# Attention value products of four heads in six pieces over six units instead of four, with their copy, transposition and normalisation placed later

## The chip, the cores and the metric

The kernel runs on one core of a Trainium2 chip. The metric is the device time of one execution in microseconds (us); three executions were timed. The engines are TensorE (PE, with its weight loads shown apart as PEld), VectorE (DVE), ScalarE (ACT), GpSimd (POOL) and SyncE (SP), which here issues most DMAs. Each engine works through its own list of instructions in order and waits on semaphores for the others.

## The reference, cut to what matters

The program is a stack of two transformer-like layers over 8 sequences ("batches") of 512 tokens with 128 features. The change touches the first part alone, a causal attention with 16 heads of 8 features and an added term in the denominator:

```python
sim = jnp.einsum('bhid,bhjd->bhij', q, k) / math.sqrt(hd)
causal_mask = jnp.triu(jnp.ones((n, n), dtype=bool), k=1)
sim = jnp.where(causal_mask, neg, sim)
exp_sim = jnp.exp(sim - jnp.max(sim, axis=-1, keepdims=True))
denom = jnp.sum(exp_sim, axis=-1, keepdims=True) + jnp.exp(denom_bias)
out = jnp.einsum('bhij,bhjd->bhid', exp_sim / denom, v)
...
return out @ Wo.T + bo
```

After it come a residual with layer norm, a mixture of experts with two experts per token, a low-rank mixer, and a second layer of experts with balanced assignment.

## The kernel before

The attention takes the first 455 us or so of 1107. It runs in eight passes, called `step(b, ...)` on every engine. In pass b the kernel does two things side by side: it takes the row maxima of the scores of batch b+1, and it computes the exponentials and value products of batch b. The 16 heads are worked on in four "quads" (q = 0 to 3) of four heads, and each quad in ten "units" (k = 0 to 9). A unit is one PSUM bank (128 x 512 in f32) of scores: units 0 to 3 hold the first key block of each head against all 512 queries, units 4 to 7 the second and the fourth, units 8 and 9 the third of two heads each.

In each unit PE writes one bank of masked scores for the maxima (`sa_unit`, lines 599 and 600, two banks in turn), then one bank of transposed scores (`st_unit`, line 623, two other banks in turn), then whatever else is placed in that unit. DVE reduces the first bank to maxima (`maxima`, lines 1338 to 1344) and ACT exponentiates the second (line 1005). With two banks each, PE can run at most two units ahead of DVE and of ACT. POOL zeroes what the causal mask drops (line 1171).

The value products `pv` (line 650) of a quad are done while the next quad's scores run, in units 0 to 3: first the first key block (512 queries wide), then the second (384), the fourth (128) and the third (256). Each is four f32 matmuls, one per head, that write 32 partitions each of `bank[4]`, so that the value sums and the sum of exponentials (a column of ones in `Vaug`) land together. ACT copies the bank to SBUF (`o_copy`, line 985), PE transposes the copy into the bank `bC` or `bA` (`tokens_first`, line 659), and DVE adds the extra term, takes the reciprocal and multiplies (`normalize`, parts 0 to 2, lines 1370, 1373, 1376).

What else stands in a pass, by unit, and is named below:

- PE: the projection of q and k of batch b+2 (`project_qk`, lines 582 and 583) in quad 1, unit 1, which needs that batch's transposed input (`xT`); the projection of v in quad 1, unit 8; the output projection of batch b-1 (line 677) in quad 1, unit 9; the transposition of the normed result of batch b-1 (`x1_transpose`, line 683) in quad 3, unit 0.
- DVE: the residual and layer norm of batch b-1 (`attention_norm`, lines 1384 to 1407) in quad 2, its last two parts, which write `Xb`, in units 8 and 9; the choice of experts for batch b-1 (`choose`) in quad 3, units 4 to 9; their slots (`positions`, ending with line 1482) in quad 0 of the next pass.
- SP: after the last transposed scores of pass b-1 it spreads half of the stored q and k over the partitions for batch b+1 (line 439, twelve DMAs), loads the residual's tokens, stores the normed rows, and then loads `xT` for batch b+2 (line 410).

PE, ACT, DVE and POOL have part of the passes in a hardware loop, so that the program names each line once for several passes. The lines that set the places before are these:

```python
if q >= 1 and k < 4: pv(b, buf, q - 1, k)                  # PE
if q == 2 and k == 6: ... tokens_first(b, 1, bC)           # PE; 7 in quad 1, 6 in quad 3
if k == 4 and q >= 1: o_copy(b, q - 1)                     # ACT
if q >= 1 and k >= 7: normalize(b, q - 1, bC, k - 7)       # DVE
```

Of the kernel before, what the change touches and what calls it, by code (L numbers as in the profile page):

```python
# [5 lines left out]
def sequence_stack_kernel(nc, I, out):  # L6
# [45 lines left out]
    with ctx:  # L52
# [526 lines left out]
        def _(pe):  # L579
# [57 lines left out]
            def pv(n, buf, q, part):  # L637

                if part != 2:
                    pe.wait_ge(exps_ready, UB * n + UNITS * q + (4, 8, 8, UNITS)[part])  # L640
                    pe.wait_ge(later_dropped, 3 * (QUADS * n + q) + (1, 2, 2, 3)[part])
                if part == 0 and not (isinstance(n, int) and n == 0 and q == 0):
                    pe.wait_ge(sums_copied, QUADS * n + q)
                pr = PR[:, q % 2]
                u = (0, 1, 3, 2)[part]
                w = S - u * P
                for j in range(4):
                    src = {0: pr[:, j, 0:w], 1: pr[:, 4 + j, 0:w], 3: pr[:, 4 + j, 3 * P:4 * P],
                           2: pr[:, 8 + j // 2, (j % 2) * 2 * P:(j % 2 + 1) * 2 * P]}[u]
                    last = mm(bank[4][32 * j:32 * j + 32, u * P:S], Vaug[buf][:, u, 4 * q + j, :], src,  # L650
                              start=(u == 0), stop=(u == 2))
                if part == 3:
                    last.then_inc(sums_ready, 1)
# [69 lines left out]
            def step(b, buf, prev=True, nxt=True, before=True):  # L723
                o = 1 - buf
                for q in range(QUADS):
# [4 lines left out]
                    for k in range(UNITS):  # L730
# [3 lines left out]
                        if q == 0 and k < 4 and prev:  # L734
                            pv(b - 1, o, 3, k)
                        if q >= 1 and k < 4:
                            pv(b, buf, q - 1, k)
# [23 lines left out]
                        if q == 1 and k == 7:  # L761
# [8 lines left out]
                        if q == 2 and k == 6:  # L770
# [8 lines left out]
                        if q == 3 and k == 6:  # L779
# [11 lines left out]
            for part in range(4):  # L791
                pv(7, 1, 3, part)
# [161 lines left out]
        def _(act):  # L954
# [42 lines left out]
            def step(b, buf, prev=True, nxt=True):  # L997
                o = 1 - buf
                for q in range(QUADS):
                    for k in range(UNITS):  # L1000
# [5 lines left out]
                        if q == 0 and k == 5 and prev:  # L1006
                            o_copy(b - 1, 3)
# [4 lines left out]
                        if k == 4 and q >= 1:  # L1012
# [273 lines left out]
        def _(dve):  # L1286
# [222 lines left out]
            def step(b, buf, prev=True, nxt=True, before=True):  # L1509

                o = 1 - buf
                for q in range(QUADS):
                    for k in range(UNITS):
                        if nxt:
                            maxima(b + 1, q, k)
                        if q == 0:
                            if prev and k < 4:
# [10 lines left out]
                        if q >= 1 and k >= 7:  # L1528
                            normalize(b, q - 1, bC, k - 7)
# [25 lines left out]
            for part in range(6):  # L1555
                positions(6, 0, part)
            for part in range(3):
# [362 lines left out]
```

## Time and profile before

| | us |
|---|---|
| three executions timed | 1110.38, 1108.34, 1104.93 (median 1108.34) |
| profiled execution: span from its first to its last instruction | 1106.7 |
| PE busy / DVE busy | 713.4 (64%) / 691.8 (63%) |
| ACT busy / POOL busy | 375.2 (34%) / 384.4 (35%) |
| mean granted clock of TensorE, share of full speed | 0.779 |

The page gives no other time of the profiled execution than its span; it lies inside the three times. Busy shares are means over stages with different limits. The matmuls are pipelined: the distance between the starts of two of them says more than the duration in the row, which contains the way through the array. A row of a timeline can merge several instructions ("x8").

### The profile page before, as it was taken

The numbers are of one execution on the slowest core, as the hardware profiler recorded it, in microseconds if no ns is written. First come the engines' busy times: TensorE is split into PE (matmuls) and PEld (weight loads), VectorE is DVE, ScalarE is ACT, GpSimd is POOL, SyncE is SP. The second block draws the span as 40 slices with busy tenths as digits, with TensorE's granted clock in tenths as the row PEclk, the third lists the DMA queues.
The fourth block names the chain that finished last, engine by engine and source line by source line (L and its number), as shares of the span: only waits on it lengthen the run. The fifth ranks groups of instructions, "written<-read, shape, count | busy, mean of one in ns | idle before, by whom it ended". The sixth has DMA issues, their size and how long they took to land.

```text
span 1106.7 us, 18677 instructions
## 1 busy us (share of the span) xinstructions
PE 713.4 (64%) x4933; PEld 434.3 (39%) x4966; DVE 691.8 (63%) x2362; ACT 375.2 (34%) x863; POOL 384.4 (35%) x501
## 2 busy tenths in 40 slices
PE   2637998989989998618999942545353232225982
PEld 1223444445445443308999941222121010113661
DVE  5545777778777874462333316888873888882423
ACT  2004665656656666405666630001010000001420
POOL 5001342545535465630000037766420000005675
PEclk7567999999999999858999985555655555556987
DMA  7751434343443432131222221122105000002120
GB/s 165 146 84 48 66 66 69 79 73 67 97 75 80 77 84 61 46 97 51 65 63 66 66 69 56 58 77 63 55 20 196 0 1 0 0 0 73 56 70 31
DMA packets 77421, 72.38 MB, mean 65 GB/s; under 512 B 15136, under 2 KB 67744, under 8 KB 77056
## 3 DMA queue, kind: packets, MB, share of 16 engines
q1 hardware_dynamic: 67440, 52.25, 21.0%
q0 software_dynamic: 6656, 14.69, 4.5%
q10 hardware_dynamic: 3264, 4.74, 1.9%
q8 instruction: 25, 0.41, 0.2%
q14 instruction: 36, 0.29, 0.1%
HBM read 46.21 MB, written 25.43 MB: 65 GB/s over the span
## 4 chain that ended last, share of the span: by engine, by line
PE 35%; DVE 27%; POOL 11%; issue 9%; DMA 8%; SPq 7%; ACT 1%; POOLq 0%; DVEq 0%
PE bank L827 6%; PE bank L818 6%; DVE arena L1747 4%; PE bank L650 4%; DMA arena<-in_xT 4%; SPq L439 3%; PE bank L599 3%; PE bank L893 3%; POOL out_x L1282 2%; DVE arena L1658 2%; PE bank L623 2%; POOL arena L1225 2%; SPq L420 2%; POOL arena L1268 2%; DVE arena L1648 1%
## 5 line engine op out<-in xcount | busy, mean ns | idle before, releaser
L1005 ACT ACTIVATE arena<-bank 128x512 f32<-128x512 f32 x320 | 187.8, 598 | 168.3 <-PE bank L623 136.3
L599 PE MATMUL bank<-arena 96*128 96x384 bf16 (+3 forms) x512 | 144.7, 323 | 60.7 <-DMA arena<-k_dram 22.9
L1338 DVE TENSOR_REDUCE M<-bank 128x1 f32<-128x512 f32 x128 | 87.4, 688 | 98.6 <-PE bank L600 94.2
L1171 POOL TENSOR_SCALAR_AFFINE_SELECT arena<-arena 128x512 f32<-128x512 f32 (+1 forms) x160 | 83.8, 545 | 146.0 <-ACT arena L1005 145.7
L1225 POOL DMA_INDIRECT arena<-ys_dram,posb x64 | 63.1, 986 | 177.8 <-DMA ys_dram<-arena 159.9
L623 PE MATMUL bank<-arena 128*128 128x128 bf16 (+3 forms) x480 | 110.7, 297 | 3.2 <-ACT arena L1005 2.9
L599 PEld LDWEIGHTS bank<-arena 96*128 96x128 bf16 x512 | 51.9, 101 | 148.3 <-issue 62.8
L600 PE MATMUL bank<-mask_a,identb 128*128 128x128 bf16 x512 | 102.2, 231 | 0.0
L650 PE MATMUL bank<-arena,Vaug 128*32 128x512 f32 (+3 forms) x1024 | 96.2, 450 | 5.6 <-ACT arena L1005 1.4
L1061 ACT ACTIVATE arena<-bank,arena 128x128 f32<-128x128 f32 x288 | 82.3, 368 | 47.9 <-PE bank L818 47.8
L1268 POOL DMA_INDIRECT arena<-xn_dram,arena x32 | 31.1, 971 | 179.2 <-DVE arena L1846 170.2
L1340 DVE TENSOR_REDUCE M<-bank 128x1 f32<-128x384 f32 x128 | 70.0, 547 | 15.3 <-PE bank L600 14.8
L827 PE MATMUL bank<-w,arena 128*128 x576 | 79.2, 281 | 0.4 <-DVE arena L1617 0.4
L818 PE MATMUL bank<-arena 128*128 128x128 f32 x576 | 79.4, 282 | 0.0
L901 PE MATMUL bank<-way,arena 128*128 128x16 bf16 x77 | 15.1, 196 | 96.4 <-DVE arena L1747 96.4
L1157 POOL DMA_INDIRECT xs_dram<-Xb,posb x64 | 62.8, 981 | 27.6 <-issue 15.6
L818 PEld LDWEIGHTS bank<-arena 128*128 128x128 f32 x576 | 71.6, 195 | 1.3
L827 PEld LDWEIGHTS bank<-w,arena 128*128 128x128 f32 x576 | 70.6, 193 | 3.0 <-issue 0.8
L1611 DVE COPY arena<-w 128x644 f32 x72 | 35.7, 496 | 50.9 <-DVE arena L1617 43.1
L1109 ACT ACTIVATE arena<-bank 128x512 f32<-128x512 f32 x8 | 4.7, 593 | 180.6 <-PE bank L929 180.6
L865 PE MATMUL bank<-uc,arena 65*128 65x128 f32 x64 | 16.6, 441 | 65.3 <-DVE arena L1675 65.3
L901 PEld LDWEIGHTS bank<-way,arena 128*128 128x128 bf16 x77 | 8.1, 105 | 123.2 <-DVE arena L1747 123.2
(249 smaller groups left out, 1412.6 us busy)
## 6 DMA issues: line engine op xcount, KB each, us to landing
arena<-q_dram SPq DMA_DIRECT2D x108, 64.0 KB
arena<-k_dram SPq DMA_DIRECT2D x108, 64.0 KB
arena<-xs_dram SPq DMA_DIRECT2D x72, 64.0 KB, 1.8
ys_dram<-arena SPq DMA_DIRECT2D x72, 64.0 KB, 1.6
xn_dram<-arena SPq DMA_DIRECT2D x8, 512.0 KB, 2.9
q_dram<-arena SPq DMA_DIRECT2D x27, 128.0 KB, 1.7
k_dram<-arena SPq DMA_DIRECT2D x27, 128.0 KB, 1.8
arena<-in_xT SPq DMA_DIRECT2D x9, 256.0 KB, 8.3
```

What stands on the lines that cost most here:

```text
L599: mm(bk[:, cols:cols + w], QP[buf][0:MROW, h, t * P:(t + 1) * P], KP[buf][0:MROW, h, 0:w], start=True, stop=False)
L600: return mm(bk[:, cols + w - P:cols + w], identb[:], mask_a[:], start=False, stop=True)
L623: return mm(bk[:, cols:cols + w], KP[buf][:, h, t * P:(t + 1) * P], QP[buf][:, h, t * P:S], start=True, stop=True)
L650: last = mm(bank[4][32 * j:32 * j + 32, u * P:S], Vaug[buf][:, u, 4 * q + j, :], src, start=(u == 0), stop=(u == 2))
L818: last = mm(bank[buf][:, f * P:(f + 1) * P], own[ring][:, f * P:(f + 1) * P], XST[buf], start=True, stop=True)
L827: last = mm(bank[2 + buf][:, 0:D], HT[buf][:, f * P:(f + 1) * P], w2[:, bass.ds(e, 1), f, :].rearrange("p o d -> p (o d)"), start=(f == 0) ...
L1005: A(PR[:, q % 2, k, :], bank[2 + u % 2][:], ACT.Exp, scale=SCALE).then_inc(exps_ready, 1)
L1061: last = A(HT[buf][:, f * P:(f + 1) * P], bank[buf][:, f * P:(f + 1) * P], ACT.Gelu_apprx_tanh, bias=own[ring][:, F + f:F + f + 1])
L1171: last = g.affine_select(out=x, in_=x, compare_op=ALU.is_ge, fill=0.0, base=0, pattern=[[0, int(x.shape[1])], [1, P]], channel_multiplier=-1)
L1225: g.indirect_dma_start(Y[b % 2][i][:, t, :], None, ys_dram, bass.IndirectOffsetOnAxis(ap=posb[b % 2][:, t, i:i + 1], axis=0)).then_inc(row ...
L1338: last = v.tensor_reduce(M[:, 3, h:h + 1], bk[:], AX.X, ALU.max)
L1340: v.tensor_reduce(M[:, 2, h:h + 1], bk[:, 0:3 * P], AX.X, ALU.max)
```

## The change

The value products of a quad are cut into six pieces and done in units 0 to 5 of the next quad: the first key block in two halves of 256 queries, the second in two of 192, then the fourth (128) and the third (256). The same columns are computed from the same data. The copy of the sums moves on ACT from unit 4 to unit 6 (5 to 6 in quad 0), the transposition on PE to unit 8 (from 7 in quad 1, from 6 in quads 2 and 3), and the normalisation on DVE from units 7 to 9 of the same quad to units 0 to 2 of the next one, in quad 0 of the next pass for the third quad. The fourth quad's normalisation stays where it was. In the last pass the third quad's is written out behind the slots of batch 6.

```diff
+            PV_PIECES = ((0, 0, 256), (0, 256, 512), (1, 0, 192), (1, 192, 384), (3, 0, 128), (2, 0, 256))
+            def pv(n, buf, q, piece):
+                u, lo, hi = PV_PIECES[piece]
+                if piece in (0, 2, 5):
+                    pe.wait_ge(exps_ready, UB * n + UNITS * q + {0: 4, 2: 8, 5: UNITS}[piece])
+                    pe.wait_ge(later_dropped, 3 * (QUADS * n + q) + {0: 1, 2: 2, 5: 3}[piece])
...
-                    last = mm(bank[4][32 * j:32 * j + 32, u * P:S], Vaug[buf][:, u, 4 * q + j, :], src,
-                              start=(u == 0), stop=(u == 2))
-                if part == 3:
+                    last = mm(bank[4][32 * j:32 * j + 32, u * P + lo:u * P + hi], Vaug[buf][:, u, 4 * q + j, :], src[:, lo:hi],
+                              start=(piece == 0), stop=(piece == 5), skip_group_check=True)
+                if piece == 5:
                     last.then_inc(sums_ready, 1)
...
-                        if q >= 1 and k < 4:
+                        if q >= 1 and k < 6:
                             pv(b, buf, q - 1, k)
...
-                        if q == 1 and k == 7:
+                        if q == 1 and k == 8:
...
-                        if q == 2 and k == 6:
+                        if q == 2 and k == 8:
...
-                        if q == 3 and k == 6:
+                        if q == 3 and k == 8:
...
-                        if k == 4 and q >= 1:
+                        if k == 6 and q >= 1:
                             o_copy(b, q - 1)
...
+                            if prev and k < 3:
+                                normalize(b - 1, 2, bC, k)
...
-                        if q >= 1 and k >= 7:
-                            normalize(b, q - 1, bC, k - 7)
+                        if q >= 2 and k < 3:
+                            normalize(b, q - 2, bC, k)
...
+            for part in range(3):
+                normalize(7, 2, bC, part)
+            dve.wait_ge(quad_normalized, QUADS * B - 1)
```

Two places in the order of instructions, before and of the changed kernel. In the changed kernel line numbers are one higher from `pv` on. On PE, quad 1 of pass 6, from unit 1 to unit 3, before (line 650 is a piece of the value products, 582 and 583 the projections of q and k):

```order
L599 MATMUL bank<-arena 128x512
L600 MATMUL bank<-mask_a,identb 128x128
L623 MATMUL bank<-arena 128x512
L650 MATMUL bank<-arena,Vaug 32x384 x4
L582 MATMUL bank<-arena,wq 128x512
L583 MATMUL bank<-arena,wk 128x512
L599 MATMUL bank<-arena 128x512
L600 MATMUL bank<-mask_a,identb 128x128
L623 MATMUL bank<-arena 128x512
L650 MATMUL bank<-arena,Vaug 32x128 x4
```

The same place in the changed kernel:

```order
L599 MATMUL bank<-arena 128x512
L600 MATMUL bank<-mask_a,identb 128x128
L623 MATMUL bank<-arena 128x512
L651 MATMUL bank<-arena,Vaug 32x256 x4
L582 MATMUL bank<-arena,wq 128x512
L583 MATMUL bank<-arena,wk 128x512
L599 MATMUL bank<-arena 128x512
L600 MATMUL bank<-mask_a,identb 128x128
L623 MATMUL bank<-arena 128x512
L651 MATMUL bank<-arena,Vaug 32x192 x4
```

Ahead of the two projections now stand two pieces of 256 queries (the other is in unit 0), where pieces of 512 and 384 stood; behind them stand 192, 192, 128 and 256, where 128 and 256 stood.

On DVE, end of quad 2 in the looped pass, before: the normalisation (1370, 1373, 1376) between the maxima (1340 to 1344) and the two writes of the normed rows (1407).

```order
L1341 TENSOR_REDUCE M<-bank 128x1
L1368 REGISTER_ALU
L1370 TENSOR_TENSOR den<-bank,expdb 128x16
L1334 REGISTER_ALU
L1344 TENSOR_REDUCE M<-bank 128x2
L1297 REGISTER_ALU
L1373 RECIPROCAL den<-den 128x16
L1404 REGISTER_ALU
L1405 REGISTER_ALU
L1407 TENSOR_SCALAR Xb<-res,mv,rstd 128x128 x2
L1334 REGISTER_ALU
L1344 TENSOR_REDUCE M<-bank 128x2
```

The same place in the changed kernel, on to the next quad's first maxima:

```order
L1342 TENSOR_REDUCE M<-bank 128x1
L1335 REGISTER_ALU
L1345 TENSOR_REDUCE M<-bank 128x2
L1405 REGISTER_ALU
L1406 REGISTER_ALU
L1408 TENSOR_SCALAR Xb<-res,mv,rstd 128x128 x2
L1335 REGISTER_ALU
L1345 TENSOR_REDUCE M<-bank 128x2
L1408 TENSOR_SCALAR Xb<-res,mv,rstd 128x128 x2
L1335 REGISTER_ALU
L1339 TENSOR_REDUCE M<-bank 128x1
L1369 REGISTER_ALU
```

The normalisation has left the stretch ahead of the normed rows; its first part now comes behind the first maxima of the quad after.

## Rows read from the trace of the kernel before

**Rows 1.** Busy time by engine in three stretches of the attention: their sum and mean.

```profile
sum 300.00, PE 271.35 PEld 141.07 DVE 225.06 ACT 181.62 POOL 134.84; mean PE 90.45 PEld 47.02 DVE 75.02 ACT 60.54 POOL 44.95
```

**Rows 2.** PE in time, pass 5, quad 2: start, duration, line, output<-input, count.

```profile
351.63 0.38 PE L599 MATMUL bank<-arena 96*128 96x512 bf16 x1
...
353.21 0.39 PE L599 MATMUL bank<-arena 96*128 96x512 bf16 x1
353.44 0.22 PE L600 MATMUL bank<-mask_a,identb 128*128 128x128 bf16 x1
353.50 0.38 PE L623 MATMUL bank<-arena 128*128 128x512 bf16 x1
...
354.59 0.39 PE L599 MATMUL bank<-arena 96*128 96x512 bf16 x1
...
355.54 0.39 PE L599 MATMUL bank<-arena 96*128 96x512 bf16 x1
...
356.71 0.34 PE L599 MATMUL bank<-arena 96*128 96x384 bf16 x1
```

**Rows 3.** Waits of PE from 90 to 460: total, times, longest.

```profile
PE bank L582 <- DMA arena<-in_xT: 8.1, 5, 2.8
```

**Rows 4.** DMA issues on SP in time, end of pass 5 and pass 6.

```profile
373.94 0.97 SPq L439 DMA_DIRECT2D arena<-q_dram  x3
...
379.50 0.35 SPq L410 DMA_DIRECT2D arena<-in_xT  x1
```

**Rows 5.** PE in time, pass 6, quad 1; in brackets idle before and releaser.

```profile
388.68 1.10 PE L582 MATMUL bank<-arena,wq 128*128 128x512 f32 x2 [1.20 <-DMA arena<-in_xT]
...
395.20 0.34 PE L599 MATMUL bank<-arena 96*128 96x384 bf16 x1 [0.33 <-DVE M L1341]
...
399.37 0.38 PE L599 MATMUL bank<-arena 96*128 96x512 bf16 x1
```

**Rows 6.** DVE in time, pass 5, quad 2.

```profile
353.77 0.69 DVE L1338 TENSOR_REDUCE M<-bank 128x1 f32<-128x512 f32 x1 [0.75 <-PE bank L600]
...
360.49 0.16 DVE L1370 TENSOR_TENSOR den<-bank,expdb 128x16 f32<-128x16 f32 x1
...
361.19 0.24 DVE L1373 RECIPROCAL den<-den 128x16 f32<-128x16 f32 x1
...
363.07 0.27 DVE L1376 TENSOR_TENSOR att<-bank,den 128x128 f32<-128x128 f32 x1
```

**Rows 7.** PE in time, pass 5, quad 3 and the start of pass 6.

```profile
363.91 0.66 PE L683 MATMUL bank<-identf,Xb 128*128 128x128 f32 x4 [0.92 <-DVE Xb L1407]
...
373.18 0.28 PE L599 MATMUL bank<-arena 96*128 96x256 bf16 x1 [0.55 <-DVE M L1341]
...
374.25 0.38 PE L599 MATMUL bank<-arena 96*128 96x512 bf16 x1 [0.33 <-DVE M L1344]
```

**Rows 8.** Three stretches: busy PE, PEld, DVE, ACT, POOL, then granted clock, DMA share, GB/s.

```profile
193.80:197.20 3.40, 3.40 (x8) 0.88 (x6) 0.25 (x1) 0.00 (x0) 2.48 (x4) 0.50 0.13 46
243.60:247.00 3.40, 3.40 (x22) 1.39 (x26) 1.00 (x3) 0.95 (x2) 2.65 (x4) 1.00 0.15 46
330.30:333.70 3.40, 3.40 (x26) 1.30 (x19) 2.44 (x10) 1.07 (x2) 0.78 (x2) 0.50 1.00 187
```

**Rows 9.** PE in time, the waits ahead of those stretches, and pass 2, quad 2.

```profile
193.13 1.47 PE L582 MATMUL bank<-arena,wq 128*128 128x512 f32 x2 [2.82 <-DMA arena<-in_xT]
...
205.50 0.38 PE L599 MATMUL bank<-arena 96*128 96x512 bf16 x1
...
243.53 0.70 PE L582 MATMUL bank<-arena,wq 128*128 128x512 f32 x1 [2.33 <-DMA arena<-in_xT]
...
329.47 0.39 PE L599 MATMUL bank<-arena 96*128 96x512 bf16 x1 [2.62 <-DVE M L1338]
```

**Rows 10.** DVE at its loop's edge, pass 5.

```profile
328.73 0.69 DVE L1338 TENSOR_REDUCE M<-bank 128x1 f32<-128x512 f32 x1 [3.63 <-issue]
```

**Rows 11.** POOL in time, behind the last pass.

```profile
460.81 0.99 POOL L1157 DMA_INDIRECT xs_dram<-Xb,posb  x1 [1.55 <-DVE posb L1482]
```

More of the change, by code:

```diff
@@ L635, in st_unit @@
                 last.then_inc(exp_scores, 1)
[L637 to L642, printed above, removed]
+            PV_PIECES = ((0, 0, 256), (0, 256, 512), (1, 0, 192), (1, 192, 384), (3, 0, 128), (2, 0, 256))
[4 more added lines that the diff above has]
+                    pe.wait_ge(later_dropped, 3 * (QUADS * n + q) + {0: 1, 2: 2, 5: 3}[piece])
+                if piece == 0 and not (isinstance(n, int) and n == 0 and q == 0):
                     pe.wait_ge(sums_copied, QUADS * n + q)
                 pr = PR[:, q % 2]
-                u = (0, 1, 3, 2)[part]
-                w = S - u * P
                 for j in range(4):
-                    src = {0: pr[:, j, 0:w], 1: pr[:, 4 + j, 0:w], 3: pr[:, 4 + j, 3 * P:4 * P],
+                    src = {0: pr[:, j, :], 1: pr[:, 4 + j, 0:3 * P], 3: pr[:, 4 + j, 3 * P:4 * P],
                            2: pr[:, 8 + j // 2, (j % 2) * 2 * P:(j % 2 + 1) * 2 * P]}[u]
-                    last = mm(bank[4][32 * j:32 * j + 32, u * P:S], Vaug[buf][:, u, 4 * q + j, :], src,
-                              start=(u == 0), stop=(u == 2))
-                if part == 3:
+                    last = mm(bank[4][32 * j:32 * j + 32, u * P + lo:u * P + hi], Vaug[buf][:, u, 4 * q + j, :], src[:, lo:hi],
+                              start=(piece == 0), stop=(piece == 5), skip_group_check=True)
+                if piece == 5:
                     last.then_inc(sums_ready, 1)
@@ L733, in step @@
                         st_unit(b, buf, q, k)
-                        if q == 0 and k < 4 and prev:
+                        if q == 0 and k < 6 and prev:
                             pv(b - 1, o, 3, k)
-                        if q >= 1 and k < 4:
+                        if q >= 1 and k < 6:
                             pv(b, buf, q - 1, k)
@@ L790, in _ @@
             ranks(6)
-            for part in range(4):
-                pv(7, 1, 3, part)
+            for piece in range(6):
+                pv(7, 1, 3, piece)
             pe.wait_ge(slots_ready, 7)
@@ L1005, in step @@
                         A(PR[:, q % 2, k, :], bank[2 + u % 2][:], ACT.Exp, scale=SCALE).then_inc(exps_ready, 1)
-                        if q == 0 and k == 5 and prev:
+                        if q == 0 and k == 6 and prev:
                             o_copy(b - 1, 3)
```

## The prediction

> **What bounds the kernel now.** I read the busy time by stretch first, then PE in time through whole passes, then the waits of PE, and for each long wait the engine behind it. PE is busy 271 of 300 us in the attention and DVE 225 [rows 1]. So PE is the engine to follow, with about 9% of its time to win at most, but what ends its idle time differs from place to place.
>
> Four kinds of waits stand in every pass. (a) In quad 1, unit 1, PE waits for the `xT` load: five times, 8.1 us in all, at most 2.8 [rows 3]. (b) In quad 3, unit 0, it waits 0.92 us for the normed rows from DVE [rows 7]. (c) In units 6 to 9 it waits a third to half a microsecond at a time for DVE's maxima: 0.55 and 0.33 in quad 3 [rows 7], 0.33 in quad 1 [rows 5]. (d) Once, in pass 5, DVE itself stands still for 3.63 us at its loop's edge, and PE behind it for 2.62 [rows 9, 10].
>
> Wait (a) decides how much the rest is worth. SP begins the twelve spreading DMAs once the last transposed scores of a pass are done (373.94), issues `xT` 5.56 us later (379.50), and PE goes on with line 582 at 388.68 [rows 4, 5]: 14.74 us from the end of the pass, of which PE used all but the 1.20 us that it idled. In the five passes that idle here, the first part of the pass (quad 0 and the first units of quad 1) runs beside a chain of SP and DMA that starts at the end of the pass before. PE work saved there only lengthens the wait. What counts in those passes is the way from line 582 to the end of the pass, and then the chain again.
>
> **The change, part by part.**
>
> *The pieces.* The unit with the 128-wide piece takes 0.95 us from start to start (354.59 to 355.54), with 256 it takes 1.17, with 384 it takes 1.38, with 512 it takes 1.58 [rows 2]: 0.21 to 0.22 for each 128 queries. Its three other matmuls start 0.23 and 0.06 apart [rows 2], and the third is as wide as the first, so they need 0.23 + 0.06 + 0.23 = 0.52. A 128-wide piece therefore costs 0.95 - 0.52 = 0.43, a 256 one 0.65, a 384 one 0.86, a 512 one 1.06; 0.21 or so of each is fixed. A 192-wide one, which the trace does not have, lies between its neighbours 0.43 and 0.65; I take 0.54, on the line. A quad's four pieces cost 1.06 + 0.86 + 0.43 + 0.65 = 3.00 now, six cost 2 x 0.65 + 2 x 0.54 + 0.43 + 0.65 = 3.46: 0.46 more PE time per quad.
>
> The Trainium skill speaks against such a cut: its page TensorEngine Tiling (Array Packing), section Tiling Modes, says that changing the tiling mode drains TensorE, and these pieces write 32 columns of the array each between full-width matmuls. The trace agrees as far as its fixed 0.21 us per piece goes; by columns alone, without that part, the cut would cost nothing and the sum below would end some 2.5 us lower.
>
> *Quad 1 behind the load.* From line 582 to the next quad PE takes 388.68 to 399.37, 10.69 us [rows 5]. Behind line 582 stood the 128 and 256 pieces (0.43 + 0.65 = 1.08); now stand 192, 192, 128 and 256 (2.16): 1.08 more. PE's listed wait there is 0.33 [rows 5], which the longer units 4 and 5 swallow. That leaves +0.7 per pass. Bounds: +0.5 if it swallows small unlisted waits too, +1.1 if it swallows none. The copy on ACT now stands at unit 6 beside the two copies of the q and k remainders, so ACT has four instructions in a row there; nothing but the output projection in unit 9 waits for what comes behind them, and units 8 and 9 are PE's longest. I take 0 for it.
>
> *Quads 2 and 3.* The normed rows are late because DVE works without a gap from its second maxima in quad 2 (353.77) on. Out of that stretch go the three instructions of the normalisation, 0.16 + 0.24 + 0.27 = 0.67 [rows 6]. In come three of the quad before, at units 0 to 2: the first fits in the 0.75 us for which DVE waits there [rows 6], the other two (0.51) lie in the stretch. It starts 0.41 earlier, as PE's first piece is 0.65 and not 1.06. Together -0.67 + 0.51 - 0.41 = -0.6 at the transposition of the normed rows. Bounds: 0 if something else sets its start, -0.92 if the whole wait goes [rows 7]. In quad 3, units 1 to 3, pieces of 0.65 + 0.54 + 0.54 stand for 0.86 + 0.43 + 0.65: -0.2. Units 4 and 5 get 0.43 + 0.65 = 1.08 more, against waits of 0.55 + 0.33 [rows 7] that fall away since DVE has 0.67 less to do there: +0.2. To the end of the pass: -0.6.
>
> So a pass that waits for `xT` changes by +0.7 - 0.6 = +0.1: five of them, +0.5. The moved transpositions and copies have the same counts; each waits for what ended two units before, as now. Nothing is queued behind them that was not before. SP's list does not change.
>
> *Pass 5* does not wait for `xT`, since DVE's edge delayed it. Here the front counts: quad 1, units 0 and 1, 2 x 0.65 for 1.06 + 0.86, -0.6, and about -0.3 in quad 0, where units 0 to 3 are 0.6 shorter, units 4 and 5 1.08 longer, and waits like those of quad 3 are filled. With +0.1 for the rest: -0.8.
>
> *Passes 0 and 7.* Pass 0 has no normed rows to wait for; I take 0, between -0.5 and +0.5. In pass 7 DVE has no maxima. Its last work, the slots of batch 6, sends POOL off at 460.81 [rows 11]; the normalisation of the third quad (0.67) stood in the way to them and now comes behind: -0.7. Its place behind is hidden, as POOL then issues eight scatters, 0.99 each [rows 11], before the chain goes on.
>
> *The clock.* After PE's wait of 2.82 us the granted clock was 0.50 in the stretch from 193.80, after 2.62 it was 0.50 from 330.30, after 2.33 it stayed 1.00 from 243.60 [rows 8, 9]. That is 1.2 for 2.4 GHz. The price: from line 582 to the next quad 193.13 to 205.50 = 12.37 us against 10.69 at full clock [rows 5, 9], +1.7. The Trainium skill says the same of the direction: TensorE: Matmul & The Clock Gate, Part 1, calls the lower clock the default that activity lifts. Now the front of each waiting pass gets 0.9 shorter (0.6 + 0.3, as in pass 5) and the load does not come sooner, so the waits grow: 1.20 to 2.1, 2.33 to 3.2, 2.82 to 3.7. The one of 3.2 passes 2.62, so I count one more fallen clock, +1.7; bounds 0 and, if the three others that wait fall too, +6.8.
>
> **Sum:** +0.5 - 0.8 + 0 - 0.7 + 1.7 = +0.7 us, on the 1106.7 us of the profiled execution, which has no time of its own beside its span: 1107.4. That execution is 1.6 below the median of the three runs, so I forecast 1109.0. A measurement of this kernel can tell about 0.5%, 5.5 us, from no change.
>
> **The rivals.**
>
> *The load comes sooner, and PE's saving shows.* If what ends wait (a) moved with PE rather than with the end of the pass, the 0.9 of five passes would count, the waits would not grow, no further clock would fall, and with the whole 0.92 gone in quad 3: 0.7 - 1.7 - 5 x (0.9 + 0.3) = -7, so 1101. For it: the waits range from 1.20 to 2.82 with the same DMAs ahead, so the landing varies. Against: SP issues the load behind a wait for the end of the pass [rows 4], and the change leaves that in place.
>
> *PE pays for every piece.* If DVE is not relieved in quads 2 and 3, because its stretch there starts no earlier and fills again, the 0.46 per quad lies on PE's path: +0.9 instead of -0.6 in six passes, +9, so 1118, slower. It decides from the point where the waits of 0.92, 0.55 and 0.33 [rows 7] remain although the pieces are longer. Against it: those waits are DVE's, and the 0.67 does leave that stretch in the order of instructions.
>
> *The clock falls in all waiting passes.* Up to 5.1 beyond my one: 1114. For it: all five waits grow. Against: two of them come only to 1.2 and 2.1, less than the 2.33 after which it held.
>
> *Nothing shows.* The gains lie in fronts that wait anyway and the costs in idle time: 1108. It cannot be told from my forecast by time, only by the waits.
>
> **How the numbers follow.** My forecast with its neighbours (none to two more fallen clocks, nothing shows) has 0.6, with a range of its own of 1106 to 1113. The sooner load has 0.22, PE paying 0.12, the clock in all passes 0.06. The range of 1101 to 1116 reaches to the first rival's value and most of the way to the second's. Faster by over 0.5% is below 1102.8: 0.22. Slower is above 1113.9: 0.18. Within: 0.6.
>
> **What would show it.** Lines 582's waits should grow by about 0.9 each, with the granted clock at 0.50 behind one more of them. Line 582 to the next quad should take 11.4 at full clock. The wait for the normed rows should fall to 0.3 to 0.9 and the start of line 683 come 0.6 earlier counted from quad 2. The end of the pass to line 582 should stay within 1 us of 14.7. A 192-wide piece should add 0.54. The slots in the last pass should be 0.7 earlier against the last scores. I am wrong if the waits for `xT` shrink or vanish, if a piece costs much more than 0.2 beyond its columns, or if ACT's four instructions hold up quad 2.

## The result, and where the time went

The changed kernel takes 1127.24 us (median of 4 runs, 1119.53 to 1129.68), the kernel before beside it 1109.36 (4 runs, 1104.93 to 1114.70). The ratio is 1.0149 with a 95% interval of 1.0102 to 1.0197: slower, where 1109.0 was forecast and a range up to 1116. The profiled execution took 1119.53 us, the least of the four and 7.7 under their median, over a span of 1117.8: 11.0 us more than the 1106.7 of before. What follows explains these 11.0; the other three executions have no trace. The two spans, cut at the places that the prediction uses (the start of line 582, and E, the first spreading DMA of SP at the end of a pass):

| stretch, us | before | after |
|---|---|---|
| start to line 582 of pass 0 | 101.07 | 97.95 |
| line 582 to E, pass 0 | 29.05 | 30.00 |
| line 582 to E, passes 1 to 6 together | 199.17 | 206.27 |
| E to the next line 582, six times | 92.09 | 98.82 |
| last E to the end | 685.34 | 684.72 |

Two rows grew by some 7 us each. (The start's -3.1 says nothing: line 582 of pass 0 begins at 101.07, 102.67 and 100.99 in before and in two kernels below that have the same program up to there.) The first row is +1.55 in passes 3 to 5, 33.03 to 34.58, and +1.28 in passes 1 and 6, 32.70 to 33.98; pass 2 had a fallen clock in before, 34.68, and none in after. Three views of pass 5 show it. PE in time, pass 5 of before (one row, against SP's 373.94 in [rows 4]), and then pass 5 of after (start, duration, line, output<-input; in brackets the idle time before and its releaser):

```profile
340.91 1.12 PE L582 MATMUL bank<-arena,wq 128*128 128x512 f32 x2
```

```profile
351.62 1.12 PE L582 MATMUL bank<-arena,wq 128*128 128x512 f32 x2
...
354.02 0.53 PE L651 MATMUL bank<-arena,Vaug 128*32 128x192 f32 x8
354.49 0.39 PE L599 MATMUL bank<-arena 96*128 96x512 bf16 x1
...
355.55 0.34 PE L599 MATMUL bank<-arena 96*128 96x384 bf16 x1
...
363.19 0.38 PE L599 MATMUL bank<-arena 96*128 96x512 bf16 x1
...
375.89 0.66 PE L684 MATMUL bank<-identf,Xb 128*128 128x128 f32 x4 [0.95 <-DVE Xb L1408]
...
399.06 1.13 PE L582 MATMUL bank<-arena,wq 128*128 128x512 f32 x2
```

SP's issues in after, the end of that pass and the load behind it:

```profile
386.20 0.97 SPq L439 DMA_DIRECT2D arena<-q_dram  x3
...
391.75 0.35 SPq L410 DMA_DIRECT2D arena<-in_xT  x1
```

Line 582 to quad 2 is 363.19 - 351.62 = 11.57 us, against 351.63 - 340.91 = 10.72 [rows 2]: +0.85. Quad 2 to E is 386.20 - 363.19 = 23.01, against 373.94 - 351.63 = 22.31 [rows 2, 4]: +0.70, where the prediction had -0.6. Of it +0.42 lies ahead of the transposition of the normed rows (375.89 - 363.19 = 12.70, against 363.91 - 351.63 = 12.28 [rows 2, 7]) and +0.28 behind it, in quad 3 (10.31 against 10.03). The wait for the normed rows is 0.95, as the 0.92 of [rows 7]: nothing was relieved. DVE in quad 2 shows where the earlier start went:

```profile
363.73 0.69 DVE L1339 TENSOR_REDUCE M<-bank 128x1 f32<-128x512 f32 x1 [0.90 <-PE bank L600]
...
364.42 0.95 DVE L1354 TENSOR_SCALAR NM<-M 128x32 bf16<-128x32 f32 x1
365.29 0.68 DVE L1339 TENSOR_REDUCE M<-bank 128x1 f32<-128x512 f32 x1
...
373.14 1.36 DVE L1408 TENSOR_SCALAR Xb<-res,mv,rstd 128x128 f32<-128x128 f32 x2
...
375.02 0.81 DVE L1408 TENSOR_SCALAR Xb<-res,mv,rstd 128x128 f32<-128x128 f32 x2
```

The second maxima start 365.29 - 363.19 = 2.10 us into the quad, as before (353.77 - 351.63 = 2.14), and not 0.41 earlier. The first step of the negation (line 1354), 0.23 before at 352.78, takes 0.95, and it ends with an instruction of POOL, the subtraction of the remainders; POOL in after, then in before:

```profile
361.73 0.19 POOL L1132 TENSOR_TENSOR pool_junk<-half 128x1 f32<-128x1 f32 x1 [4.11 <-ACT arena L1006]
...
363.06 2.27 POOL L1139 TENSOR_TENSOR arena<-arena 128x512 bf16<-128x512 f32 x2
```

```profile
350.70 2.28 POOL L1138 TENSOR_TENSOR arena<-arena 128x512 bf16<-128x512 f32 x2
```

Counted from quad 2, POOL ended it at 1.35 us before, when DVE's step had begun 0.20 ago, and at 2.14 after, when it lay beside nearly the whole step. The Trainium skill, SBUF — State Buffer, section SBUF: two separate sides, calls the port pair that DVE and GpSimd share an exclusive lock, for a DVE instruction in a two-port mode or with two inputs from SBUF, on which the loser blocks for a whole instruction. The rows agree with such a lock, though none shows in which mode the step ran: it ends 0.04 us behind POOL's 365.33, and the maxima beside it, read from PSUM, keep their 0.68.

POOL is late because ACT is: what POOL does ahead of the subtraction waits for the exponential of unit 7 (the row at 361.73), and that one starts 363.19 - 361.05 = 2.14 us ahead of quad 2 in after, 351.63 - 348.70 = 2.93 in before. ACT in quad 1 of after, then of before:

```profile
359.04 0.60 ACT L1006 ACTIVATE arena<-bank 128x512 f32<-128x512 f32 x1 [1.12 <-PE bank L623]
359.54 0.59 ACT L986 ACTIVATE OT<-bank 128x512 f32<-128x512 f32 x1
360.01 1.15 ACT L970 ACTIVATE arena<-arena 128x512 bf16<-128x512 f32 x2
361.05 0.60 ACT L1006 ACTIVATE arena<-bank 128x512 f32<-128x512 f32 x1
```

```profile
346.58 1.18 ACT L1005 ACTIVATE arena<-bank 128x512 f32<-128x512 f32 x2
347.66 1.14 ACT L969 ACTIVATE arena<-arena 128x512 bf16<-128x512 f32 x2
348.70 0.59 ACT L1005 ACTIVATE arena<-bank 128x512 f32<-128x512 f32 x1
```

Exponential, copy of the sums, two copies of the remainders: unit 6 to unit 7 is 361.05 - 359.04 = 2.01 us, and 1.53 before (unit 6 is there the second of the two exponentials in the row at 346.58).

The other row, E to line 582, grew at two places. PE's waits from 90 to 460 in after (total, times, longest), against [rows 3]:

```profile
PE bank L599 <- issue: 7.6, 2, 6.1
PE bank L599 <- DVE M L1339: 6.4, 5, 5.0
...
PE bank L582 <- DMA arena<-in_xT: 3.2, 2, 1.6
```

The 6.1 is new. It stands where PE's loop jumps back, between passes 3 and 4; no semaphore is behind it, and the instruction queue (q8: packets, MB, share) moves packets there, three from 272 to 285; over the whole span it has 38 in after and 25 in before. After:

```profile
280.69 0.61 PE L599 MATMUL bank<-arena 96*128 96x512 bf16 x1 [6.13 <-issue]
```

```profile
q8 instruction: 3, 0.05, 1.7%
...
q8 instruction: 38, 0.62, 0.2%
```

Behind it the clock is at 0.50, the lower level, and so it is behind the 5.03 us that PE waits for DVE's jump (columns as in [rows 8]):

```profile
281.00:284.40 3.40, 3.04 (x21) 0.83 (x20) 1.74 (x6) 1.05 (x2) 0.00 (x0) 0.50 1.10 203
338.40:341.80 3.40, 3.40 (x22) 0.92 (x22) 3.14 (x13) 0.99 (x2) 0.00 (x0) 0.50 0.89 210
```

E to line 582 is 21.59 over PE's jump (13.86 before) and 20.87 over DVE's (17.45 before). In the four other passes it fell by 4.4 together: the waits for the load shrank from five (8.1 in all) to two (3.2). The load itself came sooner there: PE went on 388.68 - 379.50 = 9.18 us behind its issue in pass 6 of before [rows 4, 5], and within 399.06 - 391.75 = 7.31 in after, without a wait. Why it lands sooner is open.

### The profile page after: what moved, and what is told of

Read it like the earlier page. It is cut to its first block, busy times and chain, and to the rows that moved or that the text cites. A ratio compares the mean times of both kernels' runs of the same rounds, so it can differ in the third digit from the quotient of the medians.

```text
span 1117.8 us, 19696 instructions
## 1 busy us (share of the span) xinstructions
PE 726.9 (65%) x5445; PEld 444.8 (40%) x5478; DVE 701.8 (63%) x2362; ACT 376.3 (34%) x863; POOL 385.0 (34%) x501
## 4 chain that ended last, share of the span: by engine, by line
PE 41%; DVE 27%; POOL 10%; issue 9%; SPq 6%; DMA 5%; ACT 1%; DVEq 0%; POOLq 0%; ACTq 0%
PE bank L828 6%; PE bank L819 6%; PE bank L651 6%; PE bank L599 5%; DVE arena L1753 4%; PE bank L623 4%; SPq L439 3%; PE bank L894 3%; POOL out_x L1283 2%; DVE arena L1664 2%; POOL arena L1226 2%; POOL arena L1269 2%; DVE arena L1654 2%; POOL rstdc L1143 2%; PE bank L600 1%
## 5 line engine op out<-in xcount | busy, mean ns | idle before, releaser
L599 PE MATMUL bank<-arena 96*128 96x384 bf16 (+3 forms) x512 | 147.7, 329 | 61.3 <-DMA arena<-k_dram 22.3
L651 PE MATMUL bank<-arena,Vaug 128*32 128x256 f32 (+2 forms) x1536 | 110.2, 362 | 7.3 <-POOL arena L1172 1.6
```

What stands on the lines that cost most here:

```text
L599: mm(bk[:, cols:cols + w], QP[buf][0:MROW, h, t * P:(t + 1) * P], KP[buf][0:MROW, h, 0:w], start=True, stop=False)
L651: last = mm(bank[4][32 * j:32 * j + 32, u * P + lo:u * P + hi], Vaug[buf][:, u, 4 * q + j, :], src[:, lo:hi], start=(piece == 0), stop=(pi ...
```

## The experiments

All against the kernel before on the same chip. The second column is line 582 to E in pass 5 (the second number of "six pieces in even passes" is pass 4, that of "before, DVE written out" pass 3; in pass 5 the latter had a fallen clock). The code is cut to the lines that set the places.

| kernel | 582 to E | ratio (95%) |
|---|---|---|
| before | 33.03 | 1 |
| six pieces, old places | 33.72 | 1.0115 (1.0074 to 1.0156) |
| and late normalisation | 33.87 | 1.0110 (1.0073 to 1.0147) |
| and late transposition, copy in unit 5 | 34.09 | 1.0098 (1.0063 to 1.0133) |
| changed: copy in unit 6 too | 34.58 | 1.0149 (1.0102 to 1.0197) |
| changed, negation later | 34.46 | 1.0149 (1.0109 to 1.0189) |
| four pieces, all later places | 33.88 | 1.0045 (1.0021 to 1.0070) |
| four pieces, late normalisation | 33.25 | 1.0019 (0.9998 to 1.0040) |
| four pieces, one normalisation late | 32.86 | 0.9989 (0.9966 to 1.0012) |
| changed, PE written out | 34.56 | 1.0121 (1.0088 to 1.0153) |
| six pieces, old places, PE written out | 33.78 | 1.0086 (1.0059 to 1.0113) |
| before, PE written out | 33.02 | 1.0020 (0.9993 to 1.0047) |
| six pieces in even passes | 33.88, 34.56 | 1.0144 (1.0111 to 1.0177) |
| before, halved score matmuls | 33.37 | 1.0023 (0.9997 to 1.0049) |
| before, DVE written out | 34.73, 33.03 | 1.0013 (0.9986 to 1.0039) |
| changed, both written out | 34.53 | 1.0107 (1.0063 to 1.0151) |

**The two halves of the change.** From the changed kernel: four pieces at the later places, then six pieces at the old places (with the copy in unit 5, behind the last piece):

```diff
-PV_PIECES = ((0, 0, 256), (0, 256, 512), (1, 0, 192), (1, 192, 384), (3, 0, 128), (2, 0, 256))
+PV_PIECES = ((0, 0, 512), (1, 0, 384), (3, 0, 128), (2, 0, 256))
```

> The changed kernel with four pieces in units 0 to 3 as before, but copy, transposition and normalisation at their later places. Theory (loop size): PE's loop body is as long as before, no wait between passes 3 and 4; 0.995 to 1.003. Rival 1 (the later placement makes the long wait): the 6 us stay, 1.008 to 1.018. Rival 2 (the pieces pay in every quad): 0.995 to 1.003, and the passes without a long wait are about 1 us shorter each than in the changed kernel.

```diff
-if q == 1 and k == 8:          # transposition; quads 2 and 3 likewise at 6
+if q == 1 and k == 7:
-if k == 6 and q >= 1:          # copy of the sums
+if k == 5 and q >= 1:
-if q >= 2 and k < 3:           # normalisation
+if q >= 1 and k >= 7:
```

> Six pieces over six units, but the normalisation and the transposition at their old places, and the copy of the sums in unit 5 behind the last piece, as near to its old unit 4 as six pieces allow. Theory A (the pieces cost PE time, and the later placement costs beside it): line 582 to the end of the pass is 0.8 to 1.5 us longer than before in each of six passes, the 6 us wait between passes 3 and 4 is there as well, ratio 1.007 to 1.013. Theory B (the cost comes from the later placement on DVE, ACT and POOL alone, and six pieces fill waits): 0 to 0.4 longer, ratio 1.000 to 1.005.

The pieces alone cost 0.69 us from line 582 to E, the later places alone 0.85, both 1.55: in pass 5 they add up, and quad by quad. Pass 5 in its three parts (line 582 to quad 2, on to the transposition of the normed rows, on to E):

| kernel | to quad 2 | to line 684 | to E |
|---|---|---|---|
| before (line 683) | 10.72 | 12.28 | 10.03 |
| six pieces, old places | 11.13 | 12.29 | 10.30 |
| four pieces, all later places | 11.16 | 12.69 | 10.03 |
| changed | 11.57 | 12.70 | 10.31 |

So what quad 2 lost is the later places' alone, and what quad 3 lost is the pieces' alone. In passes 1 and 6, which stand outside the loops of PE and POOL, the parts do not add up: the pieces alone cost 1.15 there, the later places 0.74 to 0.79, both 1.28. Over six passes that is 4.9 us or 0.44% for the later places: it is all of their 1.0045, which is more than the 0.995 to 1.003 that I had expected. For the pieces it is 5.1 us, 0.46% of 1.15%; the rest lies elsewhere, and in the profile of that kernel three passes had a fallen clock behind line 582 (35.30 to 35.47).

**The later places, one at a time.** From six pieces at old places, back to the changed kernel:

```diff
-if k == 6 and q >= 1:
+if k == 5 and q >= 1:
     o_copy(b, q - 1)
```

> The changed kernel with ACT's copy of the sums in unit 5 instead of unit 6 in quads 1 to 3, all else as changed. Theory A (in quad 1 ACT is the bound of unit 6, since exponential, copy and the two copies of the q and k remainders stand in a row there): exponential to exponential across that unit falls from 2.01 to about 1.5 us, line 582 to quad 2 from 11.6 to about 11.1; POOL's subtraction of the remainders comes earlier with it, so the first negation in quad 2 is shorter. Line 582 to the end of the pass falls from 34.58 to 33.9 to 34.2, ratio 1.011 to 1.013. Theory B (something else bounds unit 6): 34.4 to 34.6, 1.014 to 1.016.

The next kernel has the transposition at its old units as well:

> The changed kernel with the copy in unit 5 in quads 1 to 3 and the sums' transposition at its old units 7 and 6; only the normalisation stays at its later place. Theory A (the transposition in unit 8 meets that of the maxima there and costs its full 0.4 us in quad 2, the later normalisation costs nothing and relieves quad 3): line 582 to the end of the pass 33.1 to 33.6, against 33.72 with everything at its old place; ratio 1.008 to 1.011. Theory B (the normalisation beside the negation at the start of quad 2 is what costs): 33.9 to 34.4, ratio 1.011 to 1.014.

In pass 5 and in this order the normalisation costs 0.15, the transposition 0.22, the copy in unit 6 0.49. The transposition costs in quad 1 alone (11.13 to 11.37; quad 2 to line 684 12.43 and 12.40). The copy is the largest, in the way that theory A expected: with it in unit 5 the row of four on ACT is gone (354.19 to 355.72, 1.53 us for unit 6), quad 2 starts 0.20 earlier, POOL's subtraction ends 0.3 us earlier against quad 2's maxima, DVE's step takes 0.66 for 0.95, and line 684 comes 0.30 earlier (12.40 for 12.70). ACT and then DVE with the copy in unit 5:

```profile
354.19 0.60 ACT L1006 ACTIVATE arena<-bank 128x512 f32<-128x512 f32 x1 [0.52 <-PE bank L623]
354.68 1.14 ACT L970 ACTIVATE arena<-arena 128x512 bf16<-128x512 f32 x2
355.72 0.59 ACT L1006 ACTIVATE arena<-bank 128x512 f32<-128x512 f32 x1
```

```profile
359.37 0.66 DVE L1354 TENSOR_SCALAR NM<-M 128x32 bf16<-128x32 f32 x1
359.94 0.68 DVE L1339 TENSOR_REDUCE M<-bank 128x1 f32<-128x512 f32 x1
```

The meeting with POOL, however, comes with the six pieces and not with the copy. With six pieces at the old places the step takes 0.99, with four pieces and the copy in unit 6 it takes 0.20. The kernel with six pieces in even passes has both; DVE's step (here line 1358) in its pass 4 and in its pass 5:

```profile
312.96 0.95 DVE L1358 TENSOR_SCALAR NM<-M 128x32 bf16<-128x32 f32 x1
```

```profile
367.81 0.20 DVE L1358 TENSOR_SCALAR NM<-M 128x32 bf16<-128x32 f32 x1
```

Nor is the meeting what quad 2 lost against before: without it, four pieces at the later places need 12.69 to line 684, and with it, six at the old places need 12.29. It uses up the earlier start that the shorter first piece gives.

For the normalisation my theory was too kind: 33.87 against an expected 33.1 to 33.6, just short of its rival's 33.9 to 34.4. The timed ratios of these kernels can't be told from each other; the steps are told by the stretch alone.

**The negation out of POOL's way.**

```diff
-if nxt and k < 4:
-    negate_maxima(b + 1, 0, k)
+if nxt and 2 <= k < 6:
+    negate_maxima(b + 1, 0, k - 2)
```

> The changed kernel, with the four steps of DVE's negation of the maxima in quad 2 moved from units 0 to 3 to units 2 to 5. Theory A (DVE is held up by POOL beside it): in the changed kernel the first negation ran beside POOL's subtraction of the q and k remainders and took 0.95 us where it took 0.23 before; two units later it meets none of it, takes about 0.2 again, the transposition of the normed rows starts 0.4 to 0.7 earlier counted from quad 2 (12.70 to about 12.1), and six passes give 2.5 to 4 us: ratio to the kernel before 1.011 to 1.013 instead of 1.015. Theory B (DVE's stretch in quad 2 holds as much work as it can, whatever its order): 12.5 to 12.8 remains, ratio 1.013 to 1.017.

```profile
368.15 0.69 DVE L1339 TENSOR_REDUCE M<-bank 128x1 f32<-128x512 f32 x1 [0.90 <-PE bank L600]
369.32 0.69 DVE L1339 TENSOR_REDUCE M<-bank 128x1 f32<-128x512 f32 x1 [0.39 <-PE bank L600]
...
371.42 0.33 DVE L1354 TENSOR_SCALAR NM<-M 128x32 bf16<-128x32 f32 x1
...
379.34 0.80 DVE L1408 TENSOR_SCALAR Xb<-res,mv,rstd 128x128 f32<-128x128 f32 x2
```

The rows are of DVE in pass 5, with the negation later. The step falls to 0.33 and the second maxima come 1.17 us behind the first instead of 1.56. But DVE then waits 0.39 for PE, and the end of the pass gains only 0.12. So the meeting with POOL is real, but taking it away in this way is not worth 0.4: theory B. The order of DVE's other steps changed with it, so what the meeting alone is worth stays open.

**Is there a relief at all?** Late normalisation in the kernel before, first of all quads, then only that of the second quad, so that 0.67 leaves quad 2 and nothing comes in:

```diff
-if q >= 1 and k >= 7:
-    normalize(b, q - 1, bC, k - 7)
+if q >= 2 and k < 3:           # that of the third quad: quad 0 of the next pass
+    normalize(b, q - 2, bC, k)
```

> The kernel before with its four pieces, its copy and its transposition where they were, and only the normalisation later, as in the changed kernel. Theory A: quad 3 gains 0.5 us per pass and quad 2 loses nothing: line 582 to the end of the pass 32.4 to 32.7 against 33.03, ratio 0.997 to 0.999. Theory B (quad 2 pays with 0.4 to 0.8): 33.0 to 33.4, ratio 1.000 to 1.003.

```diff
-if q >= 1 and k >= 7:
+if q in (1, 3) and k >= 7:
     normalize(b, q - 1, bC, k - 7)
+if q == 3 and k < 3:
+    normalize(b, 1, bC, k)
```

> The kernel before, with only the second quad's normalisation moved, from quad 2, units 7 to 9, to quad 3, units 0 to 2; those of the other quads stay where they were, so nothing comes into quad 2. Theory A (the prediction's relief holds where nothing comes in): the transposition of the normed rows starts 0.4 to 0.6 earlier counted from quad 2, line 582 to the end of the pass falls from 33.03 to 32.4 to 32.7; ratio 0.996 to 0.999. Theory B (quad 3 takes it back, as its first units are DVE's as well): 32.9 to 33.1, ratio 0.999 to 1.002.

All quads: +0.22, a loss, as theory B had it. One: -0.17, between the two theories, with a wait of 0.75 for the normed rows. DVE at the end of quad 2 in before (beside [rows 6]), and then with the one normalisation gone:

```profile
360.29 0.28 DVE L1341 TENSOR_REDUCE M<-bank 128x1 f32<-128x128 f32 x1
...
360.58 0.69 DVE L1344 TENSOR_REDUCE M<-bank 128x2 f32<-128x512 f32 x1
...
361.34 1.20 DVE L1407 TENSOR_SCALAR Xb<-res,mv,rstd 128x128 f32<-128x128 f32 x2
362.47 0.68 DVE L1344 TENSOR_REDUCE M<-bank 128x2 f32<-128x512 f32 x1
...
363.27 0.59 DVE L1407 TENSOR_SCALAR Xb<-res,mv,rstd 128x128 f32<-128x128 f32 x2
```

```profile
366.73 0.28 DVE L1341 TENSOR_REDUCE M<-bank 128x1 f32<-128x128 f32 x1
...
367.02 0.69 DVE L1344 TENSOR_REDUCE M<-bank 128x2 f32<-128x512 f32 x1
367.63 1.37 DVE L1407 TENSOR_SCALAR Xb<-res,mv,rstd 128x128 f32<-128x128 f32 x2
368.91 0.68 DVE L1344 TENSOR_REDUCE M<-bank 128x2 f32<-128x512 f32 x1
369.51 0.61 DVE L1407 TENSOR_SCALAR Xb<-res,mv,rstd 128x128 f32<-128x128 f32 x2
```

The first part of the normalisation was free: line 1344 starts 0.29 us after line 1341 with it (360.29 to 360.58) and without it (366.73 to 367.02). The second was worth 0.15 (line 1344 to line 1407, 0.76 and 0.61), the third 0.20 (0.80 and 0.60), and the first write of the normed rows takes 0.15 longer to the next maxima (1.13 and 1.28), beside POOL's selections, which lie there in both. Of 0.67 listed 0.17 arrives. The ratio holds no change within its interval, so this is no better kernel that could be shown.

**The jump of PE's loop.**

```diff
-with pe.Fori(1, 3) as i:
+for i in range(1, 3):
```

> The changed kernel with PE's attention passes 2 to 5 written out one after the other instead of a hardware loop of two passes run twice; nothing else differs. Theory (loop size): the six pieces make PE's loop body 256 instructions longer (about 2000 against 1744 in two passes), so that it has to be fetched again at the jump back, 6.1 us of PE idle between passes 3 and 4 and some 2 us of low clock behind it. Then this kernel has no wait of several us there and is about 8 us faster than the changed one, 1.003 to 1.009 of the kernel before. Rival 1 (fetching is slow whenever the DMAs at the end of a pass run, loop or not): the wait stays or moves, 1.012 to 1.018. Rival 2 (PE pays for the pieces in every quad, the loop matters little): 1.012 to 1.018 with only small waits.

> The kernel before with PE's attention passes written out instead of looped, as a control. Theory (loop size): its loop body needed no second fetch, so nothing is won: 0.997 to 1.003, no long wait between passes 3 and 4. Rival 1 (fetching is slow whenever the DMAs at the end of a pass run): a new wait of several us at the end of a pass, 1.003 to 1.010.

> The changed kernel with six pieces in the passes of even number and four in those of odd number, so that PE's loop body lies half way between the two (about 1872 instructions in two passes). Theory (loop size): either the long wait between passes 3 and 4 is there in full (1.008 to 1.015), then the limit lies below 1872, or it is gone (0.998 to 1.006), then it lies above; nothing in between. Rival 2 (the pieces pay in every quad): half of the loss, 1.005 to 1.009, and no long wait decides it.

Written out, the wait is gone, but the ratio stays at 1.0121, above the 1.003 to 1.009 that my theory gave. In that profile passes 2 to 4 wait for their loads instead (2.21, 2.39, 2.18), with a fallen clock behind two of them: E to line 582 falls by 6.5 us at the jump and grows by 2.5 in the other passes together, and line 582 to E grows by 2.9. With six pieces in every other pass the wait is 3.75, neither there in full nor gone, as I had expected one or the other; why that kernel is still at 1.0144 is open (in its profile E to line 582 is 102.64 us in the six passes, and the clock fell behind line 582 in passes 2 and 6). The two passes of the loop's body hold 764 matmuls in before, 828 in this kernel, 892 in the changed one; at the old places it waits 6.33, at late ones 6.13. To tell length from pieces, the kernel before got as many matmuls more, of full width, by halves of the transposed scores and, likewise, of the 512 wide masked ones:

```diff
-return mm(bk[:, cols:cols + w], ..., QP[buf][:, h, t * P:S], start=True, stop=True)
+for lo in (0, w // 2):
+    last = mm(bk[:, cols + lo:cols + lo + w // 2], ..., start=True, stop=True)
+return last
```

> The kernel before with its 32-column pieces as they were, and its score matmuls of 256, 384 and 512 columns cut in two halves each: as many matmuls more in the body of PE's loop (128) as the changed kernel has. Theory A (the jump back of PE's loop waits for code when the body is long): between passes 3 and 4 PE waits about 6 us for nothing that a semaphore shows, beside packets of the instruction queue, and the clock falls behind it. Theory B (that wait belongs to the pieces or to the moved steps): no wait over 1 us there. The other cost of the cut, in either case, is PE's: a few us per pass.

> The kernel before with its score matmuls cut in two halves, now timed: 128 matmuls more in the body of PE's loop, a wait of 3.73 us at its jump back, and 0.34 us more from line 582 to the end of the pass (2 us in six passes, 0.2%). Theory A (the wait at the jump is on the path): 1.004 to 1.008. Theory B (the load for pass 4 is ready the sooner for PE, so the wait is given back): 1.000 to 1.003.

> Six pieces with copy, transposition and normalisation at their old places (ratio 1.0115), and PE's loop over passes 2 to 5 written out. From line 582 to the end of the pass six pieces cost 0.70 us, 4.2 us in six passes, 0.4% of the time. Theory A (the rest of the 1.15% is the wait at PE's jump back, with the half clock behind it): without the jump the ratio is 1.003 to 1.006. Theory B (the wait at the jump is given back by a shorter wait for the load, and the rest is spread over fallen clocks elsewhere): 1.008 to 1.012.

```profile
275.64 0.61 PE L601 MATMUL bank<-arena 96*128 96x256 bf16 x2 [3.73 <-issue]
```

One execution of it took 1108.04 us. The wait is there without any piece being cut, so it comes with the length of the loop's body; its size differs (3.5 and 3.73 in two executions here, 6.1 to 6.5 with six pieces, with 892 matmuls in each), and why stays open. Its price is less sure than its place: in the changed kernel E to line 582 is 7 us longer over it, but written out the ratio falls only by 0.0028 and 0.0029, about 3 us each, and the halved matmuls with their wait of 3.5 cost 1.0023, of which 0.2% is line 582 to E. Six pieces at old places with PE written out, and the halved matmuls, both came out at their theory B, by which the wait is given back at the load, for which PE then need not wait. But the intervals are as wide as the differences, so that no price is shown.

**The jump of DVE's loop.**

```diff
-with dve.Fori(0, 2) as i:
+for i in range(2):
```

> The kernel before, with DVE's loop over passes 3 to 6 written out. Theory A (the jump back costs DVE 3.63 us, and PE behind it 2.62 and a fallen clock): the wait in pass 5 goes; pass 5 then waits for its load as the others do, so 2 to 4 us come out at most: ratio 0.996 to 0.999. Theory B (the load's chain takes all of it back): 0.999 to 1.002, with a wait of 2 to 3 us for the load in pass 5. Theory C (DVE then waits for code in other places): over 1.002.

> The changed kernel, with PE's loop over passes 2 to 5 and DVE's over passes 3 to 6 written out. With PE's alone written out the ratio was 1.012. Theory A (DVE's wait of 4.8 us at its jump is the other part that six pieces cannot hide): that wait goes, ratio 1.008 to 1.010, and what is left is line 582 to the end of the pass, 1.4 us in each of six passes. Theory B (the load's chain takes it back): 1.010 to 1.013, with a wait for the load in pass 5.

In the kernel before, the 3.63 of [rows 10] go and PE waits 3.47 for the load of pass 5, with the clock fallen (34.73): the chain takes it back, theory B. In the changed kernel with both loops written out six passes wait 1.55 to 2.69 for their loads, and 1.0107 remains (theory B), of which line 582 to E is 0.8% at full clock.

## Why the prediction was wrong

**The step that failed** is "Quads 2 and 3", -0.6 to the end of the pass; it measured +0.70. Each of its terms was read as if durations could be moved. The -0.67 of the normalisation was worth 0.17 by itself (one normalisation late). The -0.41 of an earlier start did not come: 2.10 for 2.14, since DVE's negation met POOL there; with the negation later it came at the second maxima, and 0.11 of it at line 684. The +0.51 of what came in was about right (0.27 + 0.20 in after, start to start). Out and in together, -0.16 by the sum, cost 0.22 ahead of line 683 in the kernel before (12.28 to 12.50 with all normalisations late). Quad 3, which I put at nothing (-0.2 + 0.2), measured +0.28: the pieces' alone. The copy of the sums I put at zero as well; it costs 0.30 in quad 2. In passes 1 and 6 the step measured +0.40.

**ACT's four in a row** was named as what would make me wrong, and was in part: it costs 0.48 at unit 6, of which 0.20 reaches quad 2, and the copy in unit 6 costs 0.30 more in quad 2, by as much as the meeting with POOL is longer; 0.49 of line 582 to E in all.

**Quad 1 behind the load**: +0.7 forecast, +0.85 measured, inside its bounds, but by another sum, and so by luck: the pieces alone are worth 0.41 and the later places 0.44, of which 0.24 is the transposition in unit 8, counted as "each waits for what ended two units before, as now", and 0.20 the copy.

**The pieces.** 192 wide was priced at 0.54, and by the same reckoning it takes that: 355.55 - 354.49 = 1.06 for the unit, less 0.52. Two more pieces in each quad, 1.84 of PE time by this price, put 0.69 on the stretch from line 582 to E. Per pass 32 more matmuls on 32 columns cost 0.69 there, 64 more full-width ones 0.34. That agrees in direction with the rule of the Trainium skill that the prediction weighed (TensorEngine Tiling (Array Packing), section Tiling Modes: changing the mode drains TensorE), but the former are in f32, the latter in bf16, and both are partly hidden, so it does not single the rule out.

**The end of the pass to line 582**, "within 1 us of 14.7": with both loops written out it is 14.58 to 15.62 in six passes, so the chain holds as a mean. In single passes it doesn't: 12.86 in after without a wait, 16.2 in before. Hence the waits for the load in after are 1.5 and 1.6 and not 2.1 to 3.7: they shrank, which the prediction named as a sign of being wrong.

**The clock.** One more fallen clock, +1.7, did not come in the profile: in after it is 1.00 from line 582 to E in all six passes.

**Passes 0 and 7.** Pass 0 was put at 0, within 0.5, and took 0.95 more. The slots of the last pass came 0.33 earlier against the last scores (471.54 - 467.12 = 4.42 for 460.81 - 456.06 = 4.75), not 0.7.

**The jump** of PE was in no step and no rival. It, the longer wait at DVE's jump (5.6 for 3.6) and their clocks make 11.1 us of the second row, less the 4.4 of the other passes: 6.7.

**The rivals.** "PE pays for every piece" came nearest: 1118, by one of the waits that it named (0.92 became 0.95; of the 0.55 and 0.33 in quad 3 none is listed in after). But it put the price on the pieces, which carry less than half of it; the moved steps carry 0.85 of 1.55, and the jump was outside it, so that it came near by luck. Loads that came sooner, as the first rival has them, are seen (pass 6), but not its gain. The price of a fallen clock, 1.7, is right (11.38 to 13.06 from line 582 to the first exponential of quad 2 in passes 1 and 2 of before).

**What stays open**: at full clock line 582 to E is 8.8 us in six passes, 0.8%. The rest of 1.49% lies at the two jumps by the profile, but the timed runs show no price for them: some 3 us where PE's is written out, within the intervals. How many clocks fell in the executions without a trace is not known either; a fallen one behind line 582 cost 1.5 to 2.8 us in these profiles.

## What to carry to other kernels

A duration taken off an engine's list is not time off its path: read start to start what stands behind it, and what the engine's neighbour does then. When a step moves, put the lists of all engines beside each other at the new place; here pieces cut on PE delayed an exponential on ACT against the next quad, and by way of POOL that took the earlier start from DVE. And when a loop's body grows, look at its jump back.

## What the runs showed of the hardware

- PE's jump back: no wait of this kind with 764 matmuls in the loop's body, 3.75 us with 828, 3.5 to 6.5 with 892, with the clock at 0.50 behind it in the changed kernel.
- DVE's jump: 3.55 to 4.24 us in five kernels with the old normalisation, 4.84 to 6.06 in nine with one or more of its quads late. Not explained.
- A small DVE step from SBUF took 0.66 to 0.99 beside POOL's subtraction in pass 5 of the kernels with six pieces, and 0.17 to 0.23 in those with four, where the subtraction was ending or had ended; two writes of rows took 0.81 beside POOL's selections (374.73 to 375.50) and 0.59 as they ended.
- How long PE had waited for a load did not decide whether the clock fell: behind 1.78 us it stood at 0.57 in one kernel, behind 3.39 at 1.00 in another. The wait ahead of line 582, first six pieces at old places and then the same with PE written out, and behind them the stretches in the same order:

```profile
144.22 1.31 PE L582 MATMUL bank<-arena,wq 128*128 128x512 f32 x2 [1.78 <-DMA arena<-in_xT]
```

```profile
192.24 1.10 PE L582 MATMUL bank<-arena,wq 128*128 128x512 f32 x2 [3.39 <-DMA arena<-in_xT]
```

```profile
144.50:147.90 3.40, 3.40 (x7) 0.96 (x5) 0.03 (x1) 0.00 (x0) 0.00 (x0) 0.57 0.02 7
```

```profile
192.50:195.90 3.40, 3.40 (x26) 1.21 (x25) 1.11 (x3) 1.17 (x3) 2.56 (x3) 1.00 0.15 46
```
